# Expert rows in three slot sizes (256, 128, 64) with 46 weight sets, in a gated cross-attention and mixture-of-experts kernel

## The edit

The 8192 rows go to slots of three sizes: 27 of 256, 9 of 128, 10 of 64 (8704 rows), 46 slots, each with its own load of both weight parts. The order is one slot of 64, then nine times 256, 256, 256, 128, 64. An expert's row count, rounded up to 64, is split by bit masks into the three sizes; one running-maximum scan lays out all three, and a diagonal matmul spreads the slots' expert numbers. In a slot of 64 the first layer's six blocks go in two groups of three, and each second-layer matmul is cut in two with 64 weight columns and 128 moving columns, which write to the two halves of the partitions. Two slots are transposed ahead of the first layer instead of one; `w2_`, `xg` and `res` have three buffers instead of two, and the scatter is six slots behind the gather in POOL's order instead of three. The loads on SP are unrolled.

```diff
-FULL, HALF = 32, 8
-STEPS = FULL + HALF
-NQ = 2 * FULL + HALF
+SIZE = (256, 128, 64)
+CAP = (27, 9, 10)
+CUTS = (-SIZE[0],) + SIZE[1:] + tuple(-s for s in SIZE[:-1])
+NSET = sum(CAP)
+NQ = sum(s * c for s, c in zip(SIZE, CAP)) // P
...
+            step(V.tensor_tensor(li[:, :, :], nei[:, :].unsqueeze(1).to_broadcast([P, 2 * NL - 1, NE]),
+                                 cut7[:, :].unsqueeze(2).to_broadcast([P, 2 * NL - 1, NE]), ALU.bitwise_and))
...
+            step(V.tensor_tensor_scan(ends4[:, :, :].rearrange("p l e -> p (l e)"), lf7[:, 0:NL, :].rearrange("p l e -> p (l e)"),
+                                      lead[:, :, :].rearrange("p l e -> p (l e)"), 0.0, ALU.add, ALU.max))
...
-            V.tensor_tensor(fg[:, :, :], PI[:, :].unsqueeze(1).to_broadcast([P, FULL, NE]),
-                            rowj[:, 0:FULL].unsqueeze(2).to_broadcast([P, FULL, NE]), ALU.is_le)
...
-            V.tensor_scalar(eoff[:, :], esm[0:1, :, :].rearrange("p g f -> p (g f)"), float(WE), None, ALU.mult).then_inc(r_eoff, 1)
...
+                if i == 0:
+                    dve.wait_ge(r_id, 1)
+                    V.tensor_scalar(eoff[:, :], bank[0:1, 4, 0:NSET], float(WE), None, ALU.mult).then_inc(r_eoff, 1)
...
+        SEQ = [(2, 0)] + [s for i in range(CAP[1]) for s in ((0, 3 * i), (0, 3 * i + 1), (0, 3 * i + 2), (1, i), (2, i + 1))]
...
+                    groups = ((0, 1, 2), (3, 4, 5)) if least else tuple((m,) for m in range(NM))
...
+        NS, LAG = len(SL), 6
...
+        turned = lambda s: [u for u in ([], [2, 3])[s] if u < NS] if s < 2 else [u for u in (s + 2,) if u < NS]
...
-        w2_ = [sb(f"w2_{w}", [P, 2, W2C], BF16) for w in range(2)]
-        xg = [sb(f"xg{w}", [P, 2, YW]) for w in range(2)]
+        w2_ = [sb(f"w2_{w}", [P, 2, W2C], BF16) for w in range(W3)]
+        xg = [sb(f"xg{w}", [P, 2, YW]) for w in range(3)]
...
+            if n >= W3:
+                ge(sp, f_l1, done(last[n - W3]))
+            sp.dma_start(w13[n % W3][:, :, :], w_d[:, :, bass.ds(e, W13)]).then_inc(f_w1[n % W3], 16)
...
+                if small(s):
+                    for n, (l, v, c0) in enumerate(pairs):
+                        for u in range(2):
+                            mm = nc.tensor.matmul(bank[u * SM:(u + 1) * SM, 6 + w, 0:P], l, wt[:, v, c0 + u * P:c0 + (u + 1) * P],
+                                                  start=(n == 0), stop=(n == len(pairs) - 1))
...
             f_T_pe(pe, 0)
-            for s in range(STEPS):
+            f_T_pe(pe, 1)
+            for s in range(NS):
                 f_l1_pe(pe, s)
-                if s + 1 < STEPS:
-                    f_T_pe(pe, s + 1)
+                for u in turned(s):
+                    f_T_pe(pe, u)
                 if s:
                     f_l2_pe(pe, s - 1)
```

More of the change, by code:

```diff
@@ L47 @@
 SLOT = 256
-FULL, HALF = 32, 8
-GRP = FULL // HALF + 1
-STEPS = FULL + HALF
-NQ = 2 * FULL + HALF
+SIZE = (256, 128, 64)
+CAP = (27, 9, 10)
+NL = len(SIZE)
+BASE = tuple(sum(s * c for s, c in zip(SIZE[:l], CAP[:l])) for l in range(NL))
+FIRST = tuple(sum(CAP[:l]) for l in range(NL))
+CUTS = (-SIZE[0],) + SIZE[1:] + tuple(-s for s in SIZE[:-1])
+NSET = sum(CAP)
+NQ = sum(s * c for s, c in zip(SIZE, CAP)) // P
 W3 = 3
@@ L209, in consts_pool, with sets_pool @@
                     nc.gpsimd.memset(asb[w][:, g, :], 1.0).then_inc(s_mz, 1)
+        NSETC = 5 * NL - 1
+        def sets_pool(pool):
+            for l in range(NL):
+                nc.gpsimd.iota(line4[:, l:l + 1], [[1, 1]], base=BASE[l] - SIZE[l] * FIRST[l], channel_multiplier=SIZE[l],
+                               allow_small_or_imprecise_dtypes=True).then_inc(s_set, 1)
+                nc.gpsimd.memset(base4[:, l:l + 1], float(BASE[l])).then_inc(s_set, 1)
+                nc.gpsimd.memset(turn[:, l, NE - 1:NE], 1.0 - NE).then_inc(s_set, 1)
+            for l, cut in enumerate(CUTS):
+                nc.gpsimd.memset(cut7[:, l:l + 1], cut).then_inc(s_set, 1)
         NCONST = 13
         def consts_dve(dve):
+            nc.vector.memset(turn[:, :, 0:NE - 1], 1.0).then_inc(s_set1, 1)
+            nc.vector.memset(lead[:, :, :], 0.0).then_inc(s_set1, 1)
             nc.vector.memset(eps_c[:, :], LN_EPS).then_inc(s_const, 1)
@@ new lines, in r_dve @@
+            step(V.tensor_copy(lf7[:, :, :], li[:, :, :]))
+            V.tensor_tensor(thr[:, :, :], lf7[:, NL:, :], first.unsqueeze(1).to_broadcast([P, NL - 1, NE]), ALU.add)
+            step(V.tensor_tensor(lead[:, :, 0], lf7[:, 0:NL, 0], base4[:, :], ALU.add))
+            step(V.tensor_tensor_scan(ends4[:, :, :].rearrange("p l e -> p (l e)"), lf7[:, 0:NL, :].rearrange("p l e -> p (l e)"),
+                                      lead[:, :, :].rearrange("p l e -> p (l e)"), 0.0, ALU.add, ALU.max))
@@ new lines, in r_dve @@
+            V.tensor_tensor(beg4[:, :, :], ends4[:, :, :], lf7[:, 0:NL, :], ALU.subtract)
+            V.scalar_tensor_tensor(held[:, :, :], ends4[:, :, :], setp[:, 0:1], turn[:, :, :], ALU.is_le, ALU.mult)
+            step(V.tensor_tensor(past[:, :, :, :], pos[:, :, :].unsqueeze(1).to_broadcast([P, NL - 1, NE, NT]),
+                                 thr[:, :, :].unsqueeze(3).to_broadcast([P, NL - 1, NE, NT]), ALU.is_ge))
+            V.tensor_tensor(jmp[:, :, :], beg4[:, 1:, :], ends4[:, 0:NL - 1, :], ALU.subtract)
@@ new lines, in r_dve @@
+            V.tensor_tensor(off[:, :], beg4[:, 0, :], first, ALU.subtract)
+            step(V.tensor_reduce(sid[:, :], held[:, :, :].rearrange("p l e -> p (l e)"), AX.X, ALU.add))
+            V.tensor_scalar(sdg[:, :], identb[:, 0:NSET], sid[:, 0:1], None, ALU.mult).then_inc(r_dg, 1)
+            V.tensor_tensor(pos2[:, :, :], pos[:, :, :], off[:, :].unsqueeze(2).to_broadcast([P, NE, NT]), ALU.add)
+            step(V.tensor_tensor(past[:, :, :, :], past[:, :, :, :], jmp[:, :, :].unsqueeze(3).to_broadcast([P, NL - 1, NE, NT]), ALU.mult))
@@ L958, in r_dve @@
+            for l in range(NL - 1):
+                step(V.tensor_tensor(pos2[:, :, :], pos2[:, :, :], past[:, l, :, :], ALU.add))
             for k in range(2):
@@ L1035, in r_tab_dve @@
             V.tensor_scalar(tA[:, :], T1[:, :], 0.0, SKIP, ALU.is_equal, ALU.mult).then_inc(r_tab, 1)
-            for fl in range(2):
-                V.tensor_scalar(instep(TG, fl), bypos(T1, fl), -1.0, 0.0, ALU.add, ALU.max).then_inc(r_tab, 1)
+            V.tensor_scalar(TG[:, 0:NQ], T1[:, :], -1.0, 0.0, ALU.add, ALU.max).then_inc(r_tab, 1)
+            odd = slice(NQ - CAP[-1] // 2, NQ)
+            V.tensor_scalar(TG[0:SIZE[-1], NQ:], T1[SIZE[-1]:P, odd], -1.0, 0.0, ALU.add, ALU.max).then_inc(r_tab, 1)
@@ L1038, in r_tab_dve @@
             dve.wait_ge(r_tab, 6)
[L1039 to L1040 removed]
+            V.scalar_tensor_tensor(TS[:, 0:NQ], T1[:, :], -1.0, tA[:, :], ALU.add, ALU.add).then_inc(r_tab, 1)
+            V.scalar_tensor_tensor(TS[0:SIZE[-1], NQ:], T1[SIZE[-1]:P, odd], -1.0, tA[SIZE[-1]:P, odd], ALU.add, ALU.add).then_inc(r_tab, 1)
+        Slot = namedtuple("Slot", "set kind n tiles groups n0")
@@ new lines, in build, with slots @@
+        SEQ = [(2, 0)] + [s for i in range(CAP[1]) for s in ((0, 3 * i), (0, 3 * i + 1), (0, 3 * i + 2), (1, i), (2, i + 1))]
+        def slots():
+            made, n0 = [], 0
+            for n, (l, i) in enumerate(SEQ):
+                col = (BASE[l] + SIZE[l] * i) // P
+                least = l == NL - 1
+                for half in range(max(SIZE[l] // SLOT, 1)):
+                    pn = min(SIZE[l], P)
+                    tiles = [(NQ + i // 2 if least and i % 2 else col + 2 * half + j, 0, pn) for j in range(max(min(SIZE[l], SLOT) // P, 1))]
+                    groups = ((0, 1, 2), (3, 4, 5)) if least else tuple((m,) for m in range(NM))
+                    made.append(Slot(n, FIRST[l] + i, len(tiles) * pn, tiles, groups, n0))
+                    n0 += len(groups)
+            return made
@@ L1043, in build @@
+        SL = slots()
+        NS, LAG = len(SL), 6
+        last = {sl.set: s for s, sl in enumerate(SL)}
+        small = lambda s: SL[s].n < P
+        done = lambda s: SL[s].n0 + len(SL[s].groups)
+        landed = lambda s, w=None: sum(16 * len(SL[u].tiles) for u in range(s + 1) if w in (None, u % 3))
+        turned = lambda s: [u for u in ([], [2, 3])[s] if u < NS] if s < 2 else [u for u in (s + 2,) if u < NS]
+        SM = P // 2
         w13 = [sb(f"w13_{w}", [P, 2, W13], BF16) for w in range(W3)]
-        w2_ = [sb(f"w2_{w}", [P, 2, W2C], BF16) for w in range(2)]
@@ new lines, in f_w1_sync, with f_w2_sync @@
+        def f_w1_sync(sp, n):
+            e = sp.value_load(eoff[0:1, KIND[n]:KIND[n] + 1], min_val=0, max_val=(NE - 1) * WE)
+            if n >= W3:
+                ge(sp, f_l1, done(last[n - W3]))
+            sp.dma_start(w13[n % W3][:, :, :], w_d[:, :, bass.ds(e, W13)]).then_inc(f_w1[n % W3], 16)
+        def f_w2_sync(sp, n):
+            e = sp.value_load(eoff[0:1, KIND[n]:KIND[n] + 1], min_val=0, max_val=(NE - 1) * WE)
+            if n >= W3:
+                ge(sp, f_y, last[n - W3] + 1)
```

(202 more changed lines are left out.)

179 lines of the change are left out of this document (60 added, 119 removed).

## The program it belongs to

```python
x = x + jnp.tanh(g_xattn[0]) * _L0_xattn_ref(_layernorm(x), ctx_1024, ctx_1024, ...)
x = x + jnp.tanh(g_ffn[0]) * _L0_ffn_ref(_layernorm(x), w1, w2, w3, ...)

def _L0_ffn_ref(x, ...):
    scores = sigmoid(x_flat @ gate.T + bias)
    top_scores, selected = top_k(scores, 2)
    top_scores = top_scores / (sum(top_scores, -1, keepdims=True) + 1e-20)
    cw = einsum('tk,tke->te', top_scores, one_hot(selected, 9))
    for e in range(9):
        h = silu(x_flat @ ew1[e].T) * (x_flat @ ew3[e].T)
        out = out + cw[:, e:e + 1] * (h @ ew2[e].T)
```

## Baseline

| | before |
|---|---|
| median of 3 runs | 770.63 us (769.81 to 771.09) |
| the profiled execution | 770.07 us, span 768.2 us |
| PE, DVE, ACT, POOL busy | 650.4, 516.9, 387.7, 410.1 us |
| first-layer matmul of step 0 starts | 335.23 us |
| PE's last record begins | 755.17 us |
| PE busy, 350 to 750 us | 98.4 to 99.2% |
| w from w_d, each step | 1408 KB + 768 KB |

### Its profile

The page is one execution under the profiler, slowest core; times in us unless marked ns, Lnnn a source line. Parts: engine busy times, 40 slices in busy tenths (PEclk is TensorE's granted clock), DMA queues, the critical chain, the costliest instruction groups (busy, mean ns, idle before and its releaser), DMA issues.

```text
span 768.2 us, 18534 instructions
## 1 busy us (share of the span) xinstructions
PE 650.4 (85%) x6370; PEld 523.8 (68%) x6370; DVE 516.9 (67%) x1371; ACT 387.7 (50%) x987; POOL 410.1 (53%) x417
## 2 busy tenths in 40 slices
PE   3916799889989850479999999999999999999993
PEld 2412456556656640348989988989899899899892
DVE  8764899898989868934655555555655555655561
ACT  4743778878877740633444443444444334444340
POOL 5062899989999940032353543444544524444423
PEclk9965655575565555599999999999999999999997
DMA  9836798989999721634797896988977968879752
GB/s 299 270 112 165 208 308 276 286 265 288 277 289 316 246 102 14 268 104 148 217 319 231 243 320 208 284 246 253 297 258 214 320 203 277 274 236 302 240 131 45
DMA packets 85820, 179.74 MB, mean 234 GB/s; under 512 B 14881, under 2 KB 48546, under 8 KB 85730
## 3 DMA queue, kind: packets, MB, share of 16 engines
q1 hardware_dynamic: 63202, 140.10, 57.2%
q0 software_dynamic: 13824, 18.43, 11.0%
q10 hardware_dynamic: 8704, 20.06, 6.7%
HBM read 140.93 MB, written 38.67 MB: 234 GB/s over the span
## 4 chain that ended last, share of the span: by engine, by line
PE 56%; POOL 20%; DVE 9%; issue 7%; ACT 3%; DMA 2%; SPq 2%; POOLq 0%; DVEq 0%; ACTq 0%
PE bank L1110 50%; POOL whl L498 8%; POOL x L731 3%; POOL vp L579 2%; POOL qE L595 2%; POOL x L734 2%; PE bank L1104 2%; POOL kw L587 2%; DVE R L1005 1%; PE bank L312 1%; DMA EB<-e_d 1%; ACT qT L295 1%; DVE Qe L1002 1%; PE bank L748 1%; DVE wwin L239 1%
## 5 line engine op out<-in xcount | busy, mean ns | idle before, releaser
L1110 PE MATMUL bank<-xh,w 128*128 128x256 bf16 (+1 forms) x1760 | 268.2, 263 | 9.7 <-DVE xl L1166 6.5
L1092 POOL DMA_INDIRECT out<-res,TS x72 | 115.4, 1602 | 215.2 <-DVE res L1227 142.4
L1110 PE MATMUL bank<-xl,w 128*128 128x256 bf16 (+1 forms) x880 | 222.6, 263 | 0.0
L1183 ACT ACTIVATE sg<-bank 128x256 f32<-128x256 f32 (+1 forms) x240 | 86.8, 362 | 230.2 <-PE bank L1110 226.6
L1110 PEld LDWEIGHTS bank<-xh,w 128*128 128x128 bf16 x1760 | 165.7, 98 | 28.5 <-issue 11.9
L1213 DVE TENSOR_TENSOR hf<-sg,bank 128x256 f32<-128x256 f32 (+1 forms) x200 | 78.9, 394 | 120.9 <-ACT sg L1183 118.1
L1110 PE MATMUL bank<-w,hh 128*128 128x256 bf16 x864 | 140.0, 273 | 0.0
L1083 POOL DMA_INDIRECT xg<-y_d,TG x72 | 72.5, 1006 | 79.0 <-DVE TS L1040 48.4
L498 POOL TENSOR_TENSOR whl<-wst,whl 128x408 bf16<-128x408 f32 x96 | 95.2, 1018 | 35.9 <-ACT whl L483 35.9
L1110 PE MATMUL bank<-w,hlo 128*128 128x256 bf16 x360 | 98.1, 273 | 0.0
L1177 ACT CAST hh<-hf 128x256 bf16<-128x256 f32 (+1 forms) x240 | 90.4, 377 | 12.9 <-DVE hf L1215 11.8
(11 more groups left out here) (218 smaller groups left out, 1042.5 us busy)
## 6 DMA issues: line engine op xcount, KB each, us to landing
w<-w_d SPq DMA_DIRECT2D x40, 1408.0 KB
w<-w_d SPq DMA_DIRECT2D x40, 768.0 KB
wst<-in_wts SPq DMA_DIRECT2D x32, 612.0 KB, 6.0
w_d<-whl ACTq DMA_DIRECT2D x32, 612.0 KB, 6.9
vb<-in_kv SPq DMA_DIRECT2D x8, 528.0 KB, 5.1
xa<-in_x SPq DMA_DIRECT2D x8, 512.0 KB, 7.9
kT<-in_kv SPq DMA_DIRECT2D x8, 512.0 KB, 8.7
xc<-in_x SPq DMA_DIRECT2D x8, 512.0 KB, 8.1
```

Of the source, the lines that this page charges most:

```text
L1092: nc.gpsimd.indirect_dma_start(out, bass.IndirectOffsetOnAxis(ap=TS[:, c0:c0 + 1], axis=0), res[w][:, j, :], None, bounds_check=TOK - 1, o ...
L1110: mm = nc.tensor.matmul(dst, l, r, start=(n == 0), stop=(n == len(pairs) - 1))
L1183: nc.scalar.activation(sg[m % 2][0:K, 0:N], bank[0:K, 2 + (NM * w + m) % 4, 0:N], ACT.Silu).then_inc(f_sg, 1)
```

## Timing with the edit

The edit saved 2.5% of the run time.

The changed kernel takes 750.71 us (748.98 to 752.05, 4 runs) against 770.25 us before (769.81 to 771.09, 4 runs): the ratio is 0.9746, with a 95% interval of 0.9717 to 0.9774. The gain is 19.5 us. The forecast was 759 us and a gain of 11.

What follows compares the result with a forecast made beforehand. The prediction took TensorE's own time in the slots to bound the expert steps. From 770.6 us it took 6 (slot sizes), 3 (routing), 2 (lookahead) and 2 (scatter), added 2 for stalls: 759.6, say 759 us, range 750 to 769.

Steps and rivals of the forecast that it cites:

- TensorE bounds the steps: Expert steps: TensorE is 98.41 us busy of 100 at full clock, so its own time in a slot counts.
- A small slot costs 4.5 us, 3.8 to 5.9: Expert steps: TensorE's time for one 64-row slot, including 34 second-layer matmuls at up to 0.058 us each; ten slots come on top.
- the forecast's 412 us for the old sizes: Expert steps before: 32 slots of 256 rows at about 11.4 us and 8 of 128 at about 5.9.
- Transposing two ahead removes 2 us: Second expert step: two slots of lookahead should remove most of TensorE's 2.65 us wait, 2 us gained.
- Routing loses 3 us: Routing: slot-to-expert comparisons leave the serial path, 2.7 us, and about 0.5 us net ahead of them; 3 us gained.
- One scatter fewer at the end gives 2 us: End of the kernel: the last slots have one scatter fewer in the final chain, 2 us gained.
- 2 us of stalls for the weights: Expert steps: 46 weight sets ask for about 280 GB/s, 304 at full share; three buffers absorb bursts, 2 us charged.
- its own 118 MB: Expert steps: the forecast's DMA traffic, some 118 MB, taking 429 us at 275 GB/s.
- its own 406 us: Expert steps after: 361 us for 27 slots of 256 and 9 of 128, plus ten small slots; 6 us gained.
- a rate stuck at 275 GB/s: Expert steps, strongest way to end slower: DMA takes 429 us instead of 420, total about 773 us; chance of slower 0.09.

## Looking back

### Why the prediction was right in direction and range, and too small in size

The main cause of the 19.5 us gain: TensorE bounds the expert steps, and they fell from 419.9 to 395.0 us, because five slots of 256 rows, 11.4 us each, gave way to ten of 64, about 3.1 us each, and one of 128, 5.9, and because the transposes two slots ahead let TensorE run without a gap through them. With the old slot sizes and transposes two ahead the steps took 409.3 us; with the new sizes and transposes one ahead 421.7; with both old and the new buffers 420.8. Some 1 to 3 us of each of these figures is a granted clock of 0.50 in the first 20 us of the steps (1.6 before the change, 1.0 after). That doesn't change the order.

The sign of the outcome hung on a step that the forecast took for a small one. With the change complete but for the lookahead the kernel took 774.1 us, 0.5% more than before it. And that the time lies in the range of 750 to 769 us, 0.7 us inside its edge, is luck: a loss at the start of the program that wasn't in the forecast brought it there. With the start of the program put back as before, and nothing else, the kernel took 744.6 us, below the range.

- TensorE bounds the steps, so its own time in a slot counts: right. From 450 to 730 us it is busy all the time after the change, at full granted clock. But the waits between slots counted too.
- A small slot costs 4.5 us, 3.8 to 5.9: this step missed, and the measured cost is below its low end. It measured 1.93 us for 66 matmuls of 64 columns (0.029 us each, half of 0.058) and 1.07 us for the second layer, about 3.1 us. The forecast bounded the first layer well, and it came out at the low bound. It counted the second layer's 34 matmuls of 128 columns one after another, at 0.058 each even in its low end, and that is the term that was mis-sized. They write to two halves of the partitions, two of them at a time, at 0.031 each. With the second layer unsplit a small slot's took 1.98 us. Ten times 1.4 us is 14 us of forecast time that wasn't spent. Only 8 of them show in the steps: the forecast's 412 us for the old sizes were 2.7 too many (409.3 almost without waits), and its count for the new ones, 392 us with 3.1 us a small slot, is 3 short of 395.0. "TensorE: Matmul & The Clock Gate" of the Trainium skill says under "Packing small matmuls" that matmuls on different tiles of the array can run at once; here the trace agrees, with 1.07 us split and 1.98 us unsplit.
- Transposing two ahead removes 2 us: mis-sized, and the largest miss. It was 10.6 to 11.5 us at the old slot sizes and 26.8 us at the new ones (421.7 against 395.0), or about 10 and 24 with the clock taken out. The forecast looked at the one wait of 2.65 us at the second step. The others were a wait of 0.8 us behind each slot of 128, which the profile before put down to "issue" four times (3.2 us) and to `xl` three times between 350 and 750 us (2.4 us). It is the same wait each time, and all of it went with the second slot of lookahead: the second layer between the transposes and the next first layer is the short one, and doesn't cover the split of the transposed rows on ScalarE and VectorE. With the small slots and one slot of lookahead these waits came to 24.3 us, 19 of them, and ate the whole gain of the slot sizes.
- Routing loses 3 us: right. The first one-hot comparison comes 3.5 us sooner after the matmul that reads `Mb`, of which the slower first gather takes 1 back (2.4 net).
- One scatter fewer at the end gives 2 us: wrong in sign, 2.8 us were lost. Every slot's scatter waits for the one before to land, and the last slots are now 256, 128 and 64 rows, one wait more. With the old sizes the time from TensorE's last record to the end was 13.3 us, and 13.0 before; in the four profiles with three sizes it was 14.2 to 15.8.
- 2 us of stalls for the weights: none shown, at 299 to 310 GB/s and 0.91 to 0.95 of the DMA engines. The forecast asked for about 280 GB/s, but its own 118 MB over its own 406 us are 291, and over the 395 us measured 299. The way in which it would have been slower, a rate stuck at 275 GB/s, didn't come.
- Not in the forecast at all: the start of the program, about 4 to 5 us lost. With one iota fewer on GpSimd and two memsets more on VectorE, a cast on VectorE was caught in a run of memsets on GpSimd, where it took 9.69 us instead of 1.13. It is a race: the changed start was caught in four profiles of five, the old one in neither of two. With the old start alone put back the kernel took 744.6 us, 6.1 less.

The misses went both ways. In the steps the forecast had 6 us of gain and 25.0 were measured: 14.4 instead of 6 from the slot sizes, 10.6 instead of 2 from the lookahead, and 2 us of stalls that didn't come. Outside them it had 5 us of gain, and 5.5 were lost: 2.4 gained in routing, 2.8 lost at the end and 5.1 at the start. Of the 3 us by which the new sizes take longer than their slots add up to, 0.95 is the first slot's first layer, which took 2.88 us instead of 1.93 at a granted clock of 0.50, 1.1 is one wait for `xl` and 0.4 one for `hh`.

### What to carry to other kernels

Before work is cut into smaller pieces, look at what hides behind each piece. A wait of 0.8 us behind every short step is a sign that a shorter one will make it grow, and here one more step of lookahead was worth 10 to 11 us at the old sizes and 24 to 27 at the new. Waits put down to "issue" that recur at the same place of a loop, as long as their named neighbours, are likely to have the same cause: here all of them went with one change. And a change in the first two microseconds of a program can cost four to five: compare the two starts by a fixed later point before anything is read into the total. The same holds for the clock: two profiles of a stage differ by some 2 us here by the granted clock of its first microseconds alone.

### What the runs showed of the hardware

Two matmuls with 64 weight columns each, whose outputs lie in partitions 0 to 63 and 64 to 127, run side by side: 34 of 128 moving columns took 1.07 us, 17 of 256 took 1.98, both at full granted clock.

A stream of matmuls, each with its own load of 128x128 weights, ran at 0.109 us for 256 columns, 0.058 for 128 and 0.029 for 64, so the time goes by the columns, and the weight load, the same in all three, didn't set the rate down to 64. At a granted clock of 0.50 the 64-column stream ran at 0.053. The page "TensorE: Matmul & The Clock Gate" of the Trainium skill gives about 81 ns for 128 columns in a stream of weight loads and matmuls, under "Back-to-back issue gap"; the 528 matmuls of 128 columns before the change covered 30.8 us, 58 ns each, and the measurement decides.

A cast from 128x128 f32 to bf16 on VectorE took 0.46 to 1.13 us in three profiles and 9.69 to 9.80 us in four, where it ended only with a run of 21 memsets on GpSimd. "SBUF — State Buffer" of the Trainium skill says under "Who interferes with whom" that casts and copies on VectorE can use a port pair shared with GpSimd, where the one that comes first blocks the other for a whole instruction. The trace agrees that one blocks the other, but the cast was held through the whole run of memsets, which took 0.51 to 0.73 us each, and not through one.
